# Last rows by SBUF moves, fewer idle products and one wide product per kernel round in a two-stage kernel

### Which function is being tuned?

```python
# stage one: K[h, l] = 2 Re sum_n Ct[h, n] exp(dtA[h, n] l)
y = irfft(rfft(x, 2 * L) * rfft(K, 2 * L))[..., :L] + x * D[:, None]
x = x + y * (arange(L)[None, :] < len1[:, None])[:, None, :]
# stage two: weights and bias by the sample's session
xm = x * (arange(64)[None, :] < channel_counts[:, None])[:, :, None]
h = gelu(einsum('bct,bch->bht', xm, W_sess[sid]) + b_sess[sid][:, :, None], approximate=False)
out = einsum('bht,hs->bst', h, W2) + b2[None, :, None]
x = x + out * (arange(1024)[None, :] < len2[:, None])[:, None, :]
```

### What was edited?

The last four channels, not two, go from `xin` straight into `xc`; the moves of channels 60 and 61 are issued by ScalarE, which then loads channels 48 to 59 without the last pairs' stores; the order of the last moves and stores is changed. The idle products are three, not eight. In the last body GpSimd makes two pairs of picks per step, and none is left behind the loop. From the third round on, the four kernel rows of a round come from one product of 128 by 128, of which four diagonal blocks of 32 by 32 are added one by one.

```diff
+DIRECT = C - 4
-        def finish_part(queue, h, g):
-            queue.wait_ge(y_done, C - 1 + h)
-            move_part(queue, h, g, 0)
-            store_part(queue, PAIRS - 1, h, g)
-            move_part(queue, h, g, 1)
+        def finish_last(queue, g):
+            for h in range(2):
+                queue.wait_ge(y_done, C - 1 + h)
+                move_part(queue, C - 2 + h, g, 0)
+                if h == 0:
+                    move_part(queue, C - 2 + h, g, 1)
+                store_part(queue, PAIRS - 1, h, g)
+                if h == 1:
+                    move_part(queue, C - 2 + h, g, 1)
...
+        def krows(j):
+            return j if j <= AHEAD else AHEAD + (j - AHEAD) * QUAD
...
-            for h in range(2):
-                finish_part(sp, h, 0)
+            finish_last(sp, 0)
...
-                    if i > 0:
+                    if i == BODIES - 1:
+                        for n in range(2 * k, 2 * k + 2):
+                            pick_weights(i - 1 + n // PG, n % PG)
+                    elif i > 0:
                         pick_weights(i - 1, k)
             bodies_of(body1)
-            for k in range(PG):
-                pick_weights(BODIES - 1, k)
...
-            finish_part(act, 0, 1)
+            for c in range(DIRECT, C - 2):
+                act.wait_ge(y_done, c + 1)
+                for n in range(2):
+                    for g in range(2):
+                        move_part(act, c, g, n)
             for n in range(XRING):
-                act.wait_ge(y_stored[n], stores_of(n, PAIRS - 1))
+                act.wait_ge(y_stored[n], stores_of(n, DIRECT // 2))
             for b in range(2):
-                load_rows(act, b, slice(EARLY, C - 2), late_rows)
-            finish_part(act, 1, 1)
+                load_rows(act, b, slice(EARLY, DIRECT), late_rows)
+            finish_last(act, 1)
...
-                TT(krow[:], ps_k[:, 0, 0:RAD], dplace[:, bass.ds(j, 1), :].rearrange("p j b -> p (j b)"), ALU.add
-                   ).then_inc(krow_done, 1)
+                if j < AHEAD:
+                    TT(krow[:], ps_k[:, 0, 0:RAD], dplace[:, j, :], ALU.add).then_inc(krow_done, 1)
+                    return
+                for q in range(QUAD):
+                    own = slice(q * RAD, (q + 1) * RAD)
+                    TT(krow[own, :], ps_k[own, 0, own], dplace[own, j, :], ALU.add).then_inc(krow_done, 1)
...
-                need(pe, krow_done, j * 1)
+                need(pe, krow_done, krows(j))
+                if j >= AHEAD:
+                    nc.tensor.matmul(ps_k[:, 0, 0:QUAD * RAD], e2[:].rearrange("p q a -> p (q a)"),
+                                     e1[:].rearrange("p q b -> p (q b)"), start=True, stop=True).then_inc(k_done, 1)
+                    return
...
-            for _ in range(8):
+            for _ in range(3):
                 nc.tensor.matmul(ps_o[:, 0, :], ident[:], xf[:, 0, 0, :], start=True, stop=True)
...
-                    pe.wait_ge(direct_rows[0], 64)
+                    pe.wait_ge(direct_rows[0], 128)
                 elif k == 2:
-                    pe.wait_ge(direct_rows[1], 64)
+                    pe.wait_ge(direct_rows[1], 128)
```

More of the change, by code:

```diff
@@ L216, in store_part, with move_part @@
                             ).then_inc(y_stored[q % XRING], 16)
[L218 to L222, removed]
+        def move_part(queue, c, g, n):
+            h = c % 2
+            to = xc[c:c + C + 1:C, n, :].rearrange("b (m v t) -> b m v t", v=2, t=P)[:, :, g ^ h, :]
+            queue.dma_start(to, xin[g * B + 2 * n:g * B + 2 * n + 2, (c // 2) % XRING, h]
                             ).then_inc(direct_rows[n], 16)
-        def finish_part(queue, h, g):
-            queue.wait_ge(y_done, C - 1 + h)
-            move_part(queue, h, g, 0)
-            store_part(queue, PAIRS - 1, h, g)
-            move_part(queue, h, g, 1)
+        def finish_last(queue, g):
[7 more added lines that the diff above has]
+                    move_part(queue, C - 2 + h, g, 1)
         def stores_of(n, pairs):
@@ L283, in store_kernels @@
             def store_kernels(j):
-                sp.wait_ge(krow_done, j + 1)
+                sp.wait_ge(krow_done, krows(j + 1))
                 sp.dma_start(kr[bass.ds(j * QUAD, QUAD), 0:T].rearrange("h (a b) -> h a b", b=RAD),
@@ L518, in _ @@
             act.wait_ge(k_done, ROUNDS)
-            act.wait_ge(krow_done, ROUNDS)
+            act.wait_ge(krow_done, krows(ROUNDS))
             act.wait_ge(tables_done, 1)
```

### Where does the old version spend its time?

One profiled execution on the slowest core, in us unless ns is written; L12 is line 12 of the kernel. 1 busy time (PEld: TensorE's weight loads), 2 busy tenths in 40 slices (PEclk: granted clock), 3 DMA queues, 4 the chain that ended last, 5 costly groups with the idle time before them and its releaser, 6 DMA issues.

```text
span 420.3 us, 6711 instructions
## 1 busy us (share of the span) xinstructions
PE 392.6 (93%) x2264; PEld 255.2 (61%) x2264; DVE 298.5 (71%) x542; ACT 237.0 (56%) x321; POOL 119.3 (28%) x154
## 2 busy tenths in 40 slices
PE   2089899999999999999999999999999999999994
PEld 1058687887887888788788788784333233323331
DVE  6868676867867867777777675441577777777776
ACT  3565557647547547556565553531766665665662
POOL 3300001011011111101100101103566676667665
PEclk9999999999999999999999999999999999999998
DMA  2298898997899898797897897925399999999994
GB/s 61 69 271 191 217 333 239 258 346 224 244 337 266 214 323 270 185 346 229 223 345 215 243 334 205 287 63 133 89 274 294 277 266 269 286 287 266 254 312 172
DMA packets 92396, 102.14 MB, mean 243 GB/s; under 512 B 9098, under 2 KB 75858, under 8 KB 92362
## 3 DMA queue, kind: packets, MB, share of 16 engines
q1 hardware_dynamic: 59870, 85.55, 68.8%
q10 hardware_dynamic: 32492, 16.16, 14.2%
HBM read 67.80 MB, written 33.85 MB: 242 GB/s over the span
## 4 chain that ended last, share of the span: by engine, by line
PE 81%; DMA 8%; DVE 6%; issue 2%; SPq 1%; POOL 1%; ACT 0%; DVEq 0%
PE ps_y L825 37%; PE ps_y L880 12%; PE ps_t L888 10%; PE ps_y L834 7%; PE ps_y L822 6%; PE ps_t L778 6%; DMA xc<-xcd 3%; DMA b_col<-in_L_cond_b 3%; DVE z L762 2%; PE ps_t L859 2%; DMA kr<-krow 1%; POOL z L439 1%; PE ps_k L785 1%; DMA ld<-in_L_cond_log_dt 1%; SPq L319 0%
## 5 line engine op out<-in xcount | busy, mean ns | idle before, releaser
L825 PE MATMUL ps_y<-wh,xh 128*128 128x384 f32 (+2 forms) x320 | 113.1, 353 | 1.1 <-DVE wl L699 1.1
L534 ACT ACTIVATE wf<-ps_y,cols 128x512 f32<-128x512 f32 x128 | 77.6, 688 | 58.1 <-PE ps_y L880 58.0
L825 PE MATMUL ps_y<-wh,xl 128*128 128x384 f32 (+2 forms) x320 | 104.0, 325 | 0.0
L825 PE MATMUL ps_y<-wl,xh 128*128 128x384 f32 (+2 forms) x320 | 103.9, 325 | 0.0
L439 POOL TENSOR_TENSOR z<-z,xc 128x512 f32<-128x512 f32 x63 | 79.9, 1268 | 42.1 <-DVE z L762 42.0
L476 ACT COPY xf<-ps_t 128x1024 f32<-128x1024 f32 x32 | 32.5, 1015 | 98.0 <-PE ps_t L778 98.0
L825 PEld LDWEIGHTS ps_y<-wh,xh 128*128 128x128 f32 x320 | 60.2, 188 | 31.0 <-issue 27.5
L699 DVE TENSOR_TENSOR wl<-wf,wh 128x896 fp32r<-128x896 f32 x64 | 69.1, 1084 | 6.8 <-ACT wh L493 6.8
L762 DVE SCALAR_TENSOR_TENSOR z<-ps_t,b_col,tmask 128x512 f32<-128x512 f32 x64 | 47.7, 746 | 35.6 <-PE ps_t L888 35.6
L414 POOL TENSOR_TENSOR wb<-ws,cols 64x128 f32<-64x128 f32 x64 | 25.4, 397 | 162.6 <-DVE xin L703 120.7
L658 DVE TENSOR_TENSOR xl<-ps_t,xh 128x1024 fp32r<-128x1024 f32 x32 | 39.2, 1225 | 36.4 <-ACT xh L477 36.4
(11 more groups left out here) (123 smaller groups left out, 291.8 us busy)
## 6 DMA issues: line engine op xcount, KB each, us to landing
wf<-kr SPq DMA_DIRECT2D x31, 1024.0 KB, 8.3
xcd<-xin SPq DMA_DIRECT2D x126, 128.0 KB, 6.2
out<-z SPq DMA_DIRECT2D x31, 512.0 KB, 5.2
xc<-xcd SPq DMA_DIRECT2D x30, 512.0 KB, 4.3
xin<-in_x ACTq DMA_DIRECT2D x116, 128.0 KB, 6.1
xin<-in_x SPq DMA_DIRECT2D x12, 128.0 KB, 3.2
wf<-kr SPq DMA_DIRECT2D x2, 512.0 KB, 4.9
ws<-in_L_cond_W_sess SPq DMA_DIRECT2D x2, 256.0 KB, 9.8
```

The costliest lines, as they stand in the source:

```text
L534: nc.scalar.activation(hid[:, k % 4, b, :], ps_h[:, k % 2, b, :], ACT.Gelu, bias=cols[:, k // 2, b:b + 1]).then_inc(hid_done, 1)
L825: last = nc.tensor.matmul(dst, v[:, xs, h, cols], lags(w, (2 * k + h) % 4, c, duos), start=(c == 0 and t == 0), stop=False)
```

### What were the times without the change?

| | before |
| --- | --- |
| median of 3 runs (lowest, highest) | 420.9 us (420.21, 421.8) |
| profiled execution: its time, its span | 422.04 us, 420.3 us |
| granted TensorE clock, mean | 0.997 |
| busy share PE, DVE, ACT, POOL | 93%, 71%, 56%, 28% |
| PE busy in the 222 us from 40 to 262 us | 220.24 us |
| PE busy in the 120 us from 290 to 410 us | 118.78 us |
| DMA share in those two stretches | 0.90, 0.87 |
| chain that ended last | PE 81%, DMA 8%, DVE 6% |

### What did the forecast say?

The prediction took TensorE to bound both stages, with the eight idle products on the chain between them. It summed 420.9 - 3.0 (hand-off) - 1.5 (kernel rows) = 416.4 us, range 414.2 to 419.2 us.

### Did it help?

The edit saved 1.4% of the run time.

The changed kernel takes 415.31 us (median of 4 runs, 414.57 to 416.13) against 420.85 us. The ratio is 0.9857, with a 95% interval of 0.9836 to 0.9879. The profiled execution took 416.03 us, with a span of 414.3 us.

The account below looks back on a forecast made before the run.

Parts of the forecast that it names:

- the eight idle products held stage two back: Hand-off: the eight idle products fill 6.87 us from 284.89 to 291.76, and stage two's first product follows at once.
- the last moves would take their place: Hand-off: three idle products last about 2.6 us, ending near 287.5; the wait then passes to the last moves.
- stage two would start 3.0 us earlier: Hand-off: last needed move issued at 286.2, landing 2.7 us later; stage two starts near 288.8, 3.0 us earlier.
- the issue of the last needed move: Hand-off: put at 286.2, after the last masked copy's end at 285.66; before, ScalarE issued it at 287.74.
- a round of kernel rows would save up to 0.17 us: Stage one: one wide product of 0.22 us saves up to 0.17 us in each of 14 rounds, 2.4 us.
- the discount: Stage one: of the 2.4 us that the wide product could save over 14 rounds, only 1.5 us was taken.
- the next weight load was hidden: Stage one: one wide product in two passes should leave the next weight load hidden; products behind took 1.58 against 1.39 us.
- VectorE's three further additions fit into its slack: Stage one, rounds of kernel rows: the three further additions on VectorE fit into its slack; no time was added.
- the picks are off the path: Hand-off: the picks that move forward are off the path to stage two's start; no time was assigned.
- The way to slower: Start of stage two: TensorE idles over a microsecond, loses full clock, costs 7.6 us, 424 us; slower by over 0.5%: 0.07.
- stage two would keep its pace: Stage two: later loads wait for all stores, which leave some 2 us earlier, so it keeps pace and passes the gain on.

### Why was the prediction right on the way and short on the size?

The main cause of the measured gain is two separate savings. The hand-off between the stages fell from 6.96 to 3.61 us because the last moves of rows leave earlier and the idle products no longer outlast them. Stage one fell by 2.09 us because TensorE no longer switches to products of 32 result rows and back in every round of kernel rows. Forecast were 416.4 us; measured were 415.31 us, and 416.82 us when the same kernel was measured again.

- **That the eight idle products held stage two back, and that the last moves would take their place: right.** With eight idle products put back alone, the hand-off was 6.96 us again and the kernel took 419.66 us. With only the old order of moves put back it was 6.37 us and the kernel took 420.0 us. So neither edit brings the gain alone: both waits end near the same time, and the later one counts.
- **That stage two would start 3.0 us earlier: too small, it was 3.35 us.** The term that missed is the issue of the last needed move, put at 0.5 us behind the last masked copy. It left 0.04 us behind it (282.81 against 282.77). Its time to the start of stage two was 2.64 us against 2.7 forecast. That figure came from stores of 128 KB, while a move has 4 KB, so its fit was partly luck; with the old order of moves put back, where the last needed move leaves right behind the late loads, it took 3.23 us. The forecast's own terms, 286.2 and 2.7 us, add up to 288.9 us and so to 2.9 us saved, where 3.0 was taken.
- **That a round of kernel rows would save up to 0.17 us, of which 1.5 us in all were taken: the bound was right and the discount wrong.** The distance between rounds went from 16.13 to 15.97 us, 0.16 us a round, and stage one lost 2.09 us, as 13 of the 14 rounds lie in it. With the narrow products put back alone, it was 2.11 us longer again and the kernel took 418.19 us. The wide product takes 0.22 us, as forecast, 0.02 more than the narrow ones; all the gain is in the products behind it, 1.40 instead of 1.58 us.
- **Why the next weight load was hidden: the forecast left this open, and the idea that short passes expose it fell.** With the last of the four products given 128 columns but still 32 result rows, the products behind it still took 1.58 us. The same cost stands where products with 64 result rows are followed by products with 128: 1.96 against 1.75 us for the same group. It is the change of shape that costs. The Trainium skill ("TensorEngine Tiling (Array Packing)", section Key Properties) says that changing the tiling mode drains TensorE; the traces agree, at 0.19 us in the products behind a round.
- **That VectorE's three further additions fit into its slack: right.** One addition over 32 partitions takes 186 ns, as one over 128 did (185 ns). From 53.3 to 246.8 us VectorE's busy time rose from 144.18 to 154.00 us, while TensorE was busy for all of the 193.5 us in both kernels.
- **That the picks are off the path: right.** With their old order put back, together with a last product of 128 columns in each round of stage one, the hand-off was 3.59 us. The profile names a pick as the releaser of stage two, but only because one ended 0.1 us ahead.
- **The way to slower, a lost clock behind the third idle product: it did not come.** TensorE idled 0.87 us there and the granted clock stayed at 1.00. With no idle products it idled 3.43 us and stage two began at 0.50, which made its first output products 1.36 us later (6.13 against 4.77 us). So three idle products are of use, though the kernel without them took 416.95 us, within 0.2 us of the changed one measured again; the price was put too high, at 7.6 us. The Trainium skill ("TensorE: Matmul & The Clock Gate", section Part 1: The HAM clock gate) gives 1.2 GHz as the state of an idle TensorE; the trace without idle products agrees with its 0.50.
- **That stage two would keep its pace: right.** It took 128.85 us against 128.61, and 127.60 to 128.45 us in the other kernels that kept the clock. The loads of the third and fourth sample pairs left 4.64 us behind the first idle product, not 6.51 us.

What stays open is the exact size: the two measurements of the same kernel give ratios of 0.9857 and 0.9893, with intervals that barely touch. The start-up (42.9 to 44.1 us) and stage two (127.6 to 128.9 us) vary by about a microsecond each from one trace to another.

### What carries over to other kernels?

When a filler (here the idle products) and a transfer end close together, shorten both or neither: each alone moved the start by 0.6 us or nothing here, both by 3.35 us. Keep as much filler as holds the clock over the wait and no more. Group products of one shape, and price a small product by what its change of shape costs the products behind it, not by its own time alone.

### What did the runs show of the hardware that was not expected?

- Four products with 32 result rows between products of 128 cost the next group 0.19 us (1.58 against 1.39 us), with a last product of 32 columns and with one of 128; two products with 64 result rows cost theirs 0.21 us (1.96 against 1.75 us). One product of 128 by 128, which computes four times as much as the four, cost it 0.01 us at most (1.40 us).
- After TensorE had idled 3.43 and 3.63 us the granted clock was 0.50 in the next 2 us, 0.66 and 0.70 in the 2 us after that, and then 1.00. After 0.87 us of idling it was 1.00 in the next 4 us.
- The profile's releaser can be an event that merely came last ahead of the start: a pick was named in five traces in which the code did not wait for it.
